# Masking attention weights by pairs of units: one VectorE instruction of 2048 elements, and 16 units on TensorE in place of 15

### Which function is being tuned?

```python
def _L0_gnn_ref(node_features, adjacency_matrix, Wq, Wk, Wv, Wo, bo):
    ...
    scores = jnp.einsum('bhqd,bhkd->bhqk', q, k) / jnp.sqrt(jnp.float32(d))
    mask = adjacency_matrix[:, None, :, :] > 0
    scores = jnp.where(mask, scores, jnp.float32(-1000000000.0))
    w = jax.nn.softmax(scores, axis=-1)
    ctx = jnp.einsum('bhqk,bhkd->bhqd', w, v)
    ctx = ctx.transpose(0, 2, 1, 3).reshape(b, n, h * d)
    return ctx @ Wo + bo

def _L1_gnn_ref(x, adj, W, a):
    h = jnp.einsum('bsf,of->bso', x, W)
    e = f_i[:, :, None] + f_j[:, None, :]       # f_i, f_j: h @ a1, h @ a2
    e = jnp.where(e >= 0, e, ALPHA * e)
    att = jax.nn.softmax(jnp.where(adj > 0, e, NEG), axis=2)
    return jnp.einsum('bij,bjo->bio', att, h)

x = _layernorm(x + _L0_gnn_ref(x, adj, ...), axis=-1)
x = _layernorm(x + _L1_gnn_ref(x, adj, W, a), axis=-1)
```

### What was edited?

Two neighbouring units with the same chunk and key tile are masked by one VectorE instruction, which waits for the exp of the second one. `MASKED_BY` goes by pairs: `m` stood at units 3, 7, 12, 13, 24, 25, 28, 29, 34, 37, 44, 52, 53, 62, 63 and now stands at 6, 7, 12, 13, 24, 25, 28, 29, 34, 35, 44, 45, 52, 53, 62, 63. The entries of `DVE_AT` are unchanged; those of an even unit now come ahead of the mask of that unit.

```diff
-MASKED_BY = ("sssmsssmssssmmss" "ssssssssmmssmmss" "ssmssmssssssmsss" "ssssmmssssssssmm")
+MASKED_BY = ("ssssssmmssssmmss" "ssssssssmmssmmss" "ssmmssssssssmmss" "ssssmmssssssssmm")
...
 def masked_count(u):
 
-    return u + 1 - MASKED_BY[:u + 1].count("m")
+    return sum(MASKED_BY[v] == "s" for v in range(1, (u | 1) + 1, 2))
...
-            def mask_unit(u):
-                c, t, h0, per = plan.units[u]
+            def mask_pair(u):
+
+                c, t, _, per = plan.units[u]
+                assert plan.units[u - 1][:2] == (c, t) and MASKED_BY[u - 1] == MASKED_BY[u]
                 w = width_of[c]
-                to = weights[:, u % BUFFERS].rearrange("p (h n) -> p h n", h=per)
+                at = (u - 1) % BUFFERS
+                to = weights[:, at:at + 2].rearrange("p b (h n) -> p (b h) n", h=per)
                 dve.wait_ge(raw_in[t], 16)
                 dve.wait_ge(exp_done, u + 1)
-                dve.scalar_tensor_tensor(out=to, in0=raw[:, t, cols_of[c]].unsqueeze(1).to_broadcast([128, per, w]), scalar=0.0, in1=to,
+                dve.scalar_tensor_tensor(out=to, in0=raw[:, t, cols_of[c]].unsqueeze(1).to_broadcast([128, 2 * per, w]), scalar=0.0, in1=to,
                                          op0=ALU.is_gt, op1=ALU.mult).then_inc(masked, 1)
...
             for u in range(UNITS):
-                if MASKED_BY[u] != "m":
-                    mask_unit(u)
+                if u % 2 == 1 and MASKED_BY[u] != "m":
+                    mask_pair(u)
                 for name, c in DVE_AT.get(u, []):
                     job(name, c)
```

### What did one profiled run look like?

How to read it: one execution, slowest core, us unless ns; L and a number is a source line. 1 busy time by engine, 2 the same in 40 slices (tenths; PEclk the granted TensorE clock), 3 DMA queues, 4 the chain that set the end, 5 groups by cost and what they waited for, 6 DMA issues and landing times.

```text
span 136.8 us, 2494 instructions; the slowest of 8 cores (131.6 to 136.8 us)
## 1 busy us (share of the span) xinstructions
PE 121.7 (89%) x927; PEld 66.4 (49%) x927; DVE 104.0 (76%) x182; ACT 87.4 (64%) x123; POOL 17.5 (13%) x27
## 2 busy tenths in 40 slices
PE   6996908999999999999999999999999799999700
PEld 6733603551222222234655535644554499999700
DVE  4076762559698999979979879988979947399840
ACT  5183655569888999998988699499954410210070
POOL 7858000010000000000000050000040002000330
PEclk9999995555999999999999999999999999999985
DMA  3465895946797197100000000000000000000023
GB/s 100 111 226 127 220 199 90 252 158 153 186 286 280 65 206 183 39 0 0 0 5 0 0 5 0 0 0 5 0 0 0 7 0 0 7 0 0 5 58 107
DMA packets 9342, 10.53 MB, mean 77 GB/s; under 512 B 1177, under 2 KB 8038, under 8 KB 9326
## 3 DMA queue, kind: packets, MB, share of 16 engines
q1 hardware_dynamic: 9326, 10.32, 28.6%
HBM read 8.40 MB, written 1.92 MB: 75 GB/s over the span
## 4 chain that ended last, share of the span: by engine, by line
PE 72%; DMA 7%; ACT 6%; DVE 5%; issue 4%; POOL 1%; SPq 1%; DVEq 1%; ACTq 0%; POOLq 0%
PE slot L596 23%; PE acc L621 22%; PE slot L676 6%; PE slot L601 5%; DMA kst<-k_scratch 5%; PE acc L694 3%; ACT weights L807 3%; DMA k_scratch<-atts 3%; PE slot L510 2%; DVE atts L1061 2%; PE slot L640 2%; PE slot L661 2%; PE slot L650 2%; PE slot L664 1%; ACT ctxn L883 1%
## 5 line engine op out<-in xcount | busy, mean ns | idle before, releaser
L807 ACT ACTIVATE weights<-slot 128x1024 f32<-128x1024 f32 x64 | 62.8, 1028 | 10.4 <-PE slot L596 5.4
L986 DVE SCALAR_TENSOR_TENSOR weights<-raw,weights 128x1024 f32<-128x1024 int32 x49 | 57.5, 1217 | 8.5 <-ACT weights L807 8.3
L596 PE MATMUL slot<-qst,kst 97*128 97x256 bf16 (+1 forms) x192 | 42.7, 330 | 4.1 <-DMA kst<-k_scratch 4.1
L621 PE MATMUL acc<-weights,vst 128*17 128x256 f32 (+1 forms) x384 | 36.0, 459 | 0.0
L596 PEld LDWEIGHTS slot<-qst,kst 97*128 97x128 bf16 x192 | 17.4, 102 | 31.9 <-issue 16.7
L676 PE MATMUL slot<-hst,atts 128*128 128x129 f32 x128 | 16.7, 278 | 0.0
L676 PEld LDWEIGHTS slot<-hst,atts 128*128 128x128 f32 x128 | 15.3, 192 | 0.0
L925 POOL TENSOR_TENSOR rstd<-vareps,minus_half 128x2 f32<-128x2 f32 (+1 forms) x3 | 4.4, 1482 | 80.9 <-DVE vareps L1023 80.9
L601 PE MATMUL slot<-nonedge,minus 128*128 128x256 bf16 (+1 forms) x44 | 13.7, 335 | 0.0
L621 PEld LDWEIGHTS acc<-weights,vst 128*17 128x17 f32 x384 | 7.0, 96 | 13.3 <-issue 8.3
L1061 DVE SCALAR_TENSOR_TENSOR atts<-query_exp,key_floor,ceiling 128x256 f32<-128x256 f32 (+2 forms) x20 | 11.8, 639 | 0.1
(11 more groups left out here) (117 smaller groups left out, 107.0 us busy)
## 6 DMA issues: line engine op xcount, KB each, us to landing
raw<-in_adjT SPq DMA_DIRECT2D x8, 512.0 KB, 7.1
k_scratch<-atts SPq DMA_DIRECT2D x6, 128.0 KB
kst<-k_scratch SPq DMA_DIRECT2D x4, 192.0 KB, 3.5
qst<-q_scratch SPq DMA_DIRECT2D x3, 192.0 KB, 3.7
xT_sb<-in_xT SPq DMA_DIRECT2D x2, 256.0 KB, 3.7
kst<-k_scratch SPq DMA_DIRECT2D x4, 128.0 KB, 3.7
x_sb<-in_x SPq DMA_DIRECT2D x1, 512.0 KB, 6.3
qst<-q_scratch SPq DMA_DIRECT2D x3, 128.0 KB, 3.8
```

Of the source, the lines that this page charges most:

```text
L596: mm = pe.matmul(ps[:, i * w:(i + 1) * w], kst[:, h0 + i, t * 128:(t + 1) * 128], qst[:, h0 + i, cols_of[c]], start=True, stop=not by_pe)
L621: mm = pe.matmul(acc[VW * i:VW * i + HD + 1, g * HALF:g * HALF + w], vst[:, t, g * HG + i], weights[:, u % BUFFERS, at:at + w], start=(t = ...
L807: act.activation(weights[:, u % BUFFERS], place(("unit", u))[:], ACT.Exp, scale=SCALE).then_inc(exp_done, 1)
L986: dve.scalar_tensor_tensor(out=to, in0=raw[:, t, cols_of[c]].unsqueeze(1).to_broadcast([128, per, w]), scalar=0.0, in1=to, op0=ALU.is_gt, ...
```

### How long did it take before?

| | before |
|---|---|
| time, median of 3 runs | 137.53 us (137.43 to 137.95) |
| profiled execution: its time, and the span of its slowest core | 139.14 us, 136.8 us |
| TensorE busy | 121.7 us, 89% |
| VectorE busy | 104.0 us, 76% |
| ScalarE busy | 87.4 us, 64% |
| chain that ended last | TensorE 72%, DMA 7%, ScalarE 6%, VectorE 5%, issue 4% |

### What happened to the run time?

Run time went up by 1.1%.

| | before | after |
|---|---|---|
| time, median of 6 runs | 137.82 us (137.43 to 138.94) | 139.61 us (138.08 to 143.04) |
| ratio | | 1.0112, 95% interval 1.0072 to 1.0152 |
| VectorE busy, core 4 | 104.0 us | 101.2 us |

The change makes the kernel 1.1% slower: 0.0112 x 137.82 = 1.5 us, between 1.0 and 2.1 us by the interval. The experiments are compared by stretches and not by their times.

A forecast was written before the change was run, and what follows sets the result against it. The prediction took TensorE to set the pace: 137.53 us, plus 0.44 for the added TensorE mask, minus 0.2 of idle time given back, about 137.8 us, 8 times in 10 between 136.7 and 138.8 us.

The forecast's parts named there:

- TensorE sets the pace, and one more unit masked by it costs 0.44 us: From 48 to 56 us TensorE is busy 8.00 of 8 us; one added TensorE-masked unit (15 to 16) puts +0.44 us on the path.
- the moved units cost nothing: TensorE-masked units that move (3 to 6, 37 to 35) change place, not cost.
- A pair takes 2.29 us and VectorE gains 2.5 to 3.5 us, beside the path: VectorE's masks: 49 instructions become 24, about 55.0 us against 57.5 busy; most of the gain lies beside TensorE's path.
- The first unit of a pair waits one unit longer for its mask, and the distance of six to eight units between scores and contexts absorbs it: At each joined mask, waiting for the second unit's exp delays the first about one unit; contexts six to eight behind absorb it.
- VectorE ahead of time gives back 0.2 us of TensorE's idle time in the tail: From 104 to 112 us TensorE idles 0.89 us; an earlier VectorE may give back some 0.2 us.
- The prediction's other way to a gain: 2.5 us less VectorE backlog closes the 0.89 us and similar stalls, hiding the added mask: about 136.7 us; over 0.5% faster, 0.27.

### Why was the prediction wrong?

The prediction said 137.8 us, 0.2% above before; measured were 139.61 us, 1.1% slower by the ratio, outside its range of 136.7 to 138.8 us. The main cause is one VectorE instruction, the joined mask of units 58 and 59: it came behind a norm that waits for GpSimd, and TensorE and all behind it came 0.80 us later. Another 0.52 us are the added TensorE mask and the moved ones, of which 0.44 us were foreseen.

**TensorE sets the pace, and one more unit masked by it costs 0.44 us: right, a little small.** From the exp of unit 33 to that of unit 63 the changed kernel takes 40.27 us against 39.75 us, +0.52 us. 0.45 us of it stand at unit 45, the added one, whose exp waits 1.51 us for TensorE against 1.06 us. With the new list of masks alone and every other unit masked by its own VectorE instruction the stretch was 40.27 us as well. The prediction let the moved units cost nothing; between units 33 and 42 they cost the other 0.07 us.

**A pair takes 2.29 us and VectorE gains 2.5 to 3.5 us, beside the path: right.** The instruction takes 2.286 us, and VectorE's busy time falls from 104.0 to 101.2 us. None of it shortened the kernel: with 48 single masks and with 24 pairs the loop takes the same 40.27 us.

The Trainium skill, in Vector Engine (DVE) Microarchitecture Reference, Measured stream behaviour on trn2, puts the fixed cost of one instruction at about 75 ns where instructions overlap in the queue. The traces agree: three masks of 1024 elements in a row took 3.49 us, so each further one (3.49 - 1.22)/2 = 1.135 us, and a further mask of 2048 elements 4.49 - 2.29 = 2.20 us, which is 0.07 us less than two of those.

**The first unit of a pair waits one unit longer for its mask, and the distance of six to eight units between scores and contexts absorbs it: this step failed, and it is the main cause.** At every place but one between unit 33 and the end it held: there TensorE waits for no other VectorE mask. At units 58 and 59 the mask was not one unit later. The table `DVE_AT` puts the second chunk's norm at unit 58, and the mask of unit 58 moved to unit 59 and so behind that norm in VectorE's queue. VectorE then idled 0.81 us for GpSimd's `rstd`, and the pair, 2.28 us long, ended 1.50 us behind the start of the last exp, where the single mask of unit 58 had ended 0.98 us ahead of it. Of these 2.48 us the place in the queue is 1.42 us and the greater length 1.06 us. TensorE waited 0.61 us for the mask, and its transposes and all of the tail came 0.80 us later (30.46 against 29.66 us from the last exp to VectorE's last instruction). With the norm moved behind the pair, and nothing else, the tail was 29.74 us. With pairs but the 15 TensorE masks where they stood before, it was 30.46 us again. With units 58 and 59 masked by two instructions, still behind the norm, it was 30.02 us. So the place in the queue and the length of the instruction each hold a part, and either one alone is within the 1.68 us that the distance did absorb (2.48 - 0.80). With the two instructions it was the mask of the next pair that came 0.30 us late.

The change itself showed it: the entries of even units come ahead of that unit's mask. The prediction used the distance in units, which tells how long a mask may take, and did not ask what stands in VectorE's queue ahead of it.

The Trainium skill, in Perfetto Trace Analysis, Optimizing Scalar/DVE Operations, has both halves of this: larger operations can help throughput where the engine is saturated, and where it is not but makes bubbles on others, breaking instructions up may let work be done sooner. This kernel is the second case, and the traces agree with that half: VectorE was busy 76% of the span before, and breaking one pair up gave 0.44 us back. On the saturated case no run here decides.

**VectorE ahead of time gives back 0.2 us of TensorE's idle time in the tail: this step failed too.** Of the 0.89 us of idle time that it read, 0.79 us are a wait for ScalarE's copy of the last contexts (`ctxT`) and 0.10 us one for ScalarE's `xT_sb`, before and after alike. VectorE's work was not what it hung on. The prediction's other way to a gain, a shorter VectorE backlog that frees the norm and the second layer, didn't show either: with the pairs and without the added TensorE mask the stretches from unit 33 on took 0.98 us more than before.

The two pieces sum to 0.52 + 0.80 = 1.32 us, inside the measured 1.0 to 2.1 us. Ahead of unit 33, cores with the same granted clock and no delay behind unit 16 take 40.17 to 40.23 us from the first exp on, before and after. What the change does there on cores that wait for the transfer of the adjacency stays open.

### What carries over to other kernels?

When two small instructions become one, the joined one stands at the place of the later: list what lies between the two places in the engine's queue, and look for a wait on another engine among it. Add that to the greater length and compare the sum with the slack at that place: here 1.42 + 1.06 us against 1.68 us. In this kernel 2.8 us of busy time saved on an engine beside the path bought nothing, while one late instruction on it cost 0.80 us.

### What was not expected of the hardware?

The stretches repeat far better than the times do: unit 33 to 63 took 39.74 to 39.75 us on all eight cores of the execution before, while their spans lay between 131.6 and 136.8 us. A cause of 0.1 us can be read from such a stretch where whole times can't show 0.5 us.

GpSimd's `rstd`, an instruction on 128 x 2 elements, ended 0.55 to 0.56 us behind the VectorE mask that ran beside it, whether that mask took 1.22 us (1.61 us of `rstd`) or 2.29 us (2.68 us), and it took 0.70 us where no mask ran. Spans on GpSimd are rough, but VectorE's own wait behind the mask, 0.59 us in both cases, says the same. Why GpSimd is held is not shown. So a longer mask ahead of a norm makes that norm later by about the difference in length (1.06 us at the norm of the first chunk).
